# First norm by chunks, second modulation behind the linear attention, ranking spread over the first expert

**Trace summary.** One profiled execution on the slowest core, in us unless ns is written; L12 is line 12 of the kernel. 1 busy time (PEld: TensorE's weight loads), 2 busy tenths in 40 slices (PEclk: granted clock), 3 DMA queues, 4 the chain that ended last, 5 costly groups with the idle time before them and its releaser, 6 DMA issues.

```text
span 2374.5 us, 37409 instructions
## 1 busy us (share of the span) xinstructions
PE 2167.2 (91%) x13952; PEld 1873.2 (79%) x13952; DVE 1666.9 (70%) x3916; ACT 1227.7 (52%) x2322; POOL 400.0 (17%) x290
## 2 busy tenths in 40 slices
PE   4997896999999999999999999999999789999995
PEld 4785785878887878887887887887887668999995
DVE  4577677777767777767777677677677763666675
ACT  3333333656555555555555555555555443666662
POOL 1102222000100100100000000010000006566772
PEclk7998997999999999999999999999999889999998
DMA  7000001000000000000000000000000112455654
GB/s 218 1 2 11 15 15 36 1 1 1 19 1 1 19 1 1 19 1 1 19 1 1 1 19 1 1 18 1 1 1 1 35 43 101 141 180 185 201 189 156
DMA packets 70105, 98.44 MB, mean 41 GB/s; under 512 B 6460, under 2 KB 60735, under 8 KB 69952
## 3 DMA queue, kind: packets, MB, share of 16 engines
q1 hardware_dynamic: 66208, 87.95, 11.8%
q0 software_dynamic: 3744, 8.43, 1.0%
HBM read 79.77 MB, written 18.43 MB: 41 GB/s over the span
## 4 chain that ended last, share of the span: by engine, by line
PE 67%; DVE 16%; issue 7%; DMA 4%; ACT 3%; POOL 3%; SPq 1%; DVEq 0%; ACTq 0%; POOLq 0%
PE bank L1914 57%; PE bank L2326 6%; DVE x L1505 4%; DVE pT_lo L1476 3%; POOL egu_lo L851 2%; DMA raw_gu<-in_gu_dram 1%; DVE zT_lo L1483 1%; POOL parts L860 1%; DVE prob L1456 1%; PE bank L2005 1%; DMA parts<-ys,xg 1%; DVE QT_lo L1430 1%; PE bank L2024 1%; ACT QT_hi L1819 1%; DMA wmod<-in_wmod_dram 1%
## 5 line engine op out<-in xcount | busy, mean ns | idle before, releaser
L1867 ACT ACTIVATE pT_hi<-bank 128x512 fp32r<-128x512 f32 (+3 forms) x640 | 326.6, 533 | 414.9 <-PE bank L2326 414.7
L1476 DVE TENSOR_TENSOR pT_lo<-bank,pT_hi 128x512 fp32r<-128x512 f32 (+3 forms) x640 | 378.1, 607 | 118.8 <-ACT pT_hi L1867 105.8
L1839 ACT ACTIVATE prob<-prob,nmax 128x1024 f32<-128x1024 f32 (+7 forms) x384 | 343.0, 895 | 76.9 <-DVE nmax L1464 76.6
L1456 DVE TENSOR_SCALAR_CACHE_REDUCE prob<-bank 128x512 f32<-128x512 f32 (+2 forms) x576 | 322.0, 594 | 0.0
L2326 PE MATMUL bank<-ident,prob 128*128 128x128 f32 x2176 | 321.3, 273 | 0.0
L2326 PEld LDWEIGHTS bank<-ident,prob 128*128 128x128 f32 x2176 | 265.6, 141 | 55.0 <-issue 0.4
L1914 PE MATMUL bank<-pT_hi,V_hi 128*128 128x512 f32 (+3 forms) x640 | 261.9, 409 | 36.8 <-DVE pT_lo L1476 36.5
L1914 PE MATMUL bank<-KT_hi,QT_hi 128*128 128x512 f32 (+3 forms) x640 | 260.3, 407 | 26.6 <-DVE prob L1456 24.9
L1914 PE MATMUL bank<-pT_hi,V_lo 128*128 128x512 f32 (+3 forms) x640 | 235.1, 367 | 0.0
L1914 PE MATMUL bank<-KT_hi,QT_lo 128*128 128x512 f32 (+3 forms) x640 | 233.6, 365 | 0.0
L1914 PE MATMUL bank<-KT_lo,QT_hi 128*128 128x512 f32 (+3 forms) x640 | 233.3, 365 | 0.0
(11 more groups left out here) (335 smaller groups left out, 5153.5 us busy)
## 6 DMA issues: line engine op xcount, KB each, us to landing
raw_gu<-in_gu_dram SPq DMA_DIRECT2D x48, 704.0 KB, 4.3
raw_dn<-in_down_dram SPq DMA_DIRECT2D x24, 640.0 KB, 4.2
rows<-blank SPq DMA_DIRECT2D x1, 5934.0 KB, 30.1
xg<-rows SPq DMA_DIRECT2D x23, 258.0 KB, 2.8
part<-parts SPq DMA_DIRECT2D x8, 512.0 KB, 7.1
wmod<-in_wmod_dram SPq DMA_DIRECT2D x2, 1536.0 KB, 9.7
x<-in_x_dram SPq DMA_DIRECT2D x4, 512.0 KB, 9.1
wkq<-in_w_k_dram SPq DMA_DIRECT2D x16, 128.0 KB, 2.2
```

The lines of the kernel that those rows point to most:

```text
L1456: ins = dve.tensor_scalar(p[:, at0 + c * CH:at0 + c * CH + n], b[:, 0:n], 1.0, LOWEST, ALU.mult, ALU.max, accum_out=p[:, at0 + width + c:a ...
L1476: dve.tensor_tensor(pT_lo[:, s, r0:CH], bank[S_RING + s][:, r0:CH], pT_hi[:, s, r0:CH].bitcast(F32), ALU.subtract).then_inc(s_plo, 1)
L1839: return act.activation(p, p, ACT.Exp, bias=nmax[:, q, r:r + 1], accum_out=rsum[:, half, q, r:r + 1])
L1867: act.activation(pT_hi[:, s, r0:CH], bank[S_RING + s][:, r0:CH], ACT.Copy).then_inc(s_phi, 1)
```

**Old kernel.**

- time, median of 3 (us): 2373.79 (2371.79 to 2379.3)
- the profiled execution's own time (us): 2376.48
- its span (us): 2374.5
- TensorE matmul busy: 2167.2 us, 91%
- VectorE busy: 1666.9 us, 70%
- ScalarE busy: 1227.7 us, 52%
- GpSimd busy: 400.0 us, 17%
- mean granted TensorE clock: 0.968
- chain that ended last: PE 67%, DVE 16%, issue 7%, DMA 4%, ACT 3%, POOL 3%

**Task.**

```python
x = L0_attn_x                                     # (1, 2048, 256), float32
mod = _silu(L0_c) @ L0_wmod                       # six rows: sa, ca, ga, sb, cb, gb; |ga|, |gb| at least 0.25
h = layernorm(x) * (1 + ca) + sa
x = x + ga * linear_attention(h)                  # 16 heads of 16, block decay, rms norm, gate u, W_out
h = layernorm(x) * (1 + cb) + sb
x = x + gb * mixture0(h)                          # 8 experts of 96, each token in its top 2
mod = _silu(L1_c) @ L1_wmod                       # the second modulation, from weights alone
h = layernorm(x) * (1 + ca) + sa
x = x + ga * softmax_attention(h)                 # 16 heads of 128, causal
h = layernorm(x) * (1 + cb) + sb
x = x + gb * mixture1(h)                          # 8 experts of 704, top 2, and a base expert
```

**Patch.** The first norm becomes a function of its own that takes statistics, square roots and normalised rows by chunks of four tiles; the least-gates clamp comes last. The second modulation's matmuls come behind the linear attention on TensorE, and ScalarE copies its results out; its buffers are kept through the attention, whose `vt`, `kd` and second mask buffer move elsewhere. The slope loads go from SyncE's queue to ScalarE's. In the first mixture the down product uses 96 rows in place of 128, the memsets of the padding are gone, and the ranking is cut in two around the front of the first expert's second chunk, with that expert taken out of the loop. In the second mixture the lo part of gate and up goes from GpSimd to VectorE. The core of the diff:

```diff
-        kd = sb("kd", [P, 2, D], where=st)
-        by_wmod = wmod[:, :, :].rearrange("p k n -> p (k n)")
-        AM = H0 * P
-        amat = [sb("amat", [P, HG, 2 * G0, P], where=st)[:, :, :, :],
-                by_wmod[:, 0:AM].rearrange("p (r j m) -> p r j m", r=HG, j=2 * G0)]
-        vt = by_wmod[:, AM:AM + 4 * D].rearrange("p (a n) -> p a n", a=2)
+        kd = wkvu[:, 0, 0:2 * D].rearrange("p (a n) -> p a n", a=2)
+        amat = [sb(f"amat{n}", [P, HG, 2 * G0, P], where=st) for n in range(2)]
+        vt = wqk[:, :, :].rearrange("p k n -> p (k n)").rearrange("p (a n) -> p a n", a=2)
...
+        MODULATION = KB * 6 * D + 2 * KB + KB * P + 4 * D + 64
+        sb("modulation_kept", [P, MODULATION], where=st)
...
-            sp.dma_start(nslope[:, :], slope.rearrange("h a b -> (a b) h").to_broadcast([P, H0])).then_inc(a_loaded[3], 16)
-            with nc.allow_non_contiguous_dma(reason="one slope for each head"):
-                for r in range(HC):
-                    sp.dma_start(nslope_s[r * D0:(r + 1) * D0, :],
-                                 slope[r::HC].rearrange("h a b -> (a b) h").to_broadcast([D0, G0])).then_inc(a_loaded[4], 16)
...
-            pool.wait_ge(mod_step, 10)
-            pool.memset(vt, 0.0).then_inc(a_sel, 1)
             pool.wait_ge(a_exp, H0)
             pool.affine_select(out=decay[:, :, :, :].rearrange("p r g m -> p (r g) m"),
                                in_=decay[:, :, :, :].rearrange("p r g m -> p (r g) m"),
                                compare_op=ALU.is_ge, fill=0.0, base=0,
                                pattern=[[0, H0], [1, P]], channel_multiplier=-1).then_inc(a_sel, 1)
+            pool.wait_ge(a_loaded[0], 16)
+            pool.tensor_copy(wqk_hi[:, :, :], wqk[:, :, :]).then_inc(a_split, 1)
+            pool.wait_ge(a_split, 2)
+            pool.tensor_tensor(wqk_lo[:, :, :], wqk[:, :, :], wqk_hi[:, :, :].bitcast(F32), ALU.subtract).then_inc(a_split, 1)
+            pool.wait_ge(a_split, 3)
+            pool.memset(vt, 0.0).then_inc(a_sel, 1)
+            pool.wait_ge(a_loaded[1], 16)
+            pool.tensor_copy(wkvu_hi[:, :, :], wkvu[:, :, :]).then_inc(a_split, 1)
+            pool.wait_ge(a_split, 4)
+            pool.tensor_tensor(wkvu_lo[:, :, :], wkvu[:, :, :], wkvu_hi[:, :, :].bitcast(F32), ALU.subtract).then_inc(a_split, 1)
+
+            pool.wait_ge(mod_step, 5)
...
-                low, pad = routing[0][3], F_L[0]
+                low = routing[0][3]
                 pool.memset(low[:, :, :], 1.0).then_inc(m_zero, 1)
-                for zeroed, b in enumerate((mdn[pad:P, 0, :], hid_hi[pad:P, :, :].bitcast(F32), hid_lo[pad:P, :, :].bitcast(F32))):
-                    pool.wait_ge(m_zero, zeroed + 1)
-                    pool.memset(b, 0.0).then_inc(m_zero, 1)
-                pool.wait_ge(m_zero, 4)
+                pool.wait_ge(m_zero, 1)
...
-                def rows_ready(n):
+                def rows_ready(n, at):
 
                     pool.wait_ge(e_y, n(2, 4))
+                    pool.tensor_tensor(mark[:, at], one[:, :], one[:, :], ALU.mult)
...
                 def slot(u, i=None):
 
-                    if u < TILES - 1:
-                        next_lo(0, half_of(u + 1), number(u, i))
                     if u >= 2:
-                        rows_ready(number(u - 2, i))
-                    if u < TILES - 1:
-                        next_lo(1, half_of(u + 1), number(u, i))
-                    if u >= 2:
+                        rows_ready(number(u - 2, i), slice(u - 2, u - 1) if i is None else bass.ds(i * EVERY + (u - 2), 1))
...
+            def first_norm():
+
+                xh, hfb = mo(0)
+                first = work.at() + 2
+
+                def moments(c):
+                    at, done = slice(c * TC, (c + 1) * TC), 9 * c + TC
+                    statistics(0, range(c * TC, (c + 1) * TC))
+                    dve.wait_ge(n_step[0], done)
+                    dve.tensor_tensor(msum[:, at], stats[:, at, 1], stats[:, at, 4], ALU.add).then_inc(n_step[0], 1)
+                    dve.tensor_tensor(mdif[:, at], stats[:, at, 1], stats[:, at, 4], ALU.subtract).then_inc(n_step[0], 1)
+                    dve.tensor_tensor(vsum[:, at], stats[:, at, 2], stats[:, at, 5], ALU.add).then_inc(n_step[0], 1)
+                    dve.wait_ge(n_step[0], done + 3)
+                    dve.tensor_tensor(mdif[:, at], mdif[:, at], mdif[:, at], ALU.mult).then_inc(n_step[0], 1)
+                    dve.tensor_scalar(msum[:, at], msum[:, at], 0.5, None, ALU.mult).then_inc(n_step[0], 1)
+                    dve.wait_ge(n_step[0], done + 4)
+                    dve.scalar_tensor_tensor(vsum[:, at], mdif[:, at], D / 4, vsum[:, at], ALU.mult, ALU.add).then_inc(n_var, 1)
+
+                def normalised(c):
+                    at = slice(c * TC, (c + 1) * TC)
+                    dve.wait_ge(n_std[0], c + 1)
+                    dve.reciprocal(rstd[:, at], rstd[:, at]).then_inc(n_inv, 1)
+                    dve.wait_ge(n_inv, c + 1)
+                    dve.wait_ge(n_step[0], 9 * c + 9)
+                    if c >= 2:
+                        dve.wait_ge(work_full, first + KB * (c - 1))
+                    for t in range(c * TC, (c + 1) * TC):
+                        dve.tensor_scalar(xh[:, kept(0, t), 0:D], x[:, t, :], msum[:, t:t + 1], rstd[:, t:t + 1],
+                                          ALU.subtract, ALU.mult).then_inc(n_xhat[0], 1)
+
+                def turned(c):
+                    for k in range(KB):
+                        u, cut = c * KB + k, slice(c * CH, (c + 1) * CH)
+                        dve.wait_ge(work_free, work.next() + 1)
+                        dve.tensor_tensor(h_lo[:, k, cut], hfb[:, u % 4, :], h_hi[:, k, cut].bitcast(F32), ALU.subtract).then_inc(n_lo[0], 1)
+
+                wide(0)
+                moments(0)
+                moments(1)
+                normalised(0)
+                columns_out()
+                moments(2)
+                normalised(1)
+                gates_out()
+                moments(3)
+                normalised(2)
+                turned(0)
+                normalised(3)
+                for c in range(1, NC_):
+                    turned(c)
+                least_gates(0)
...
+                    if T == NT // 2:
+                        wide(1)
...
-                for _ in ranks(n, done):
-                    pass
-                for _ in shares(n, done):
-                    pass
+                ranked = ranks(n, done)
+                next(ranked)
...
-                rounds = (T - 1) // 2
+                rounds = (T - 2) // 2
                 front(0, 0, 0)
+                for _ in range(4):
+                    next(ranked)
+                front(0, 0, 1)
+                for _ in ranked:
+                    pass
+                for _ in shares(n, done):
+                    pass
+                back(0, 0, 0)
+                columns(1)
+                least_gates(1)
+                for c in range(1, NC_):
+                    front(*((0, 0, c + 1) if c < NC_ - 1 else (1, 1, 0)))
+                    back(0, 0, c)
...
+                    def next_lo(k):
+
+                        if i is None and u == 0 and k == 0:
+                            dve.wait_ge(e_glo, KB)
+                        dve.wait_ge(e_ghi, n(2, k + 3))
+                        dve.tensor_tensor(egu_lo[half_of(u + 1)][:, k, :], raw_gu[:, k, :], egu_hi[half_of(u + 1)][:, k, :].bitcast(F32),
+                                          ALU.subtract).then_inc(e_glo, 1)
...
+                        if x_ < KB and more:
+                            next_lo(x_)
...
-            statistics(0, range(NT))
-            modulation(0)
-            norm(0, NT)
             tables()
-            modulation(1)
+            first_norm()
             linear_attention()
+            work.fixed += 2
...
+            def first_norm():
+
+                _, hfb = mo(0)
                 work.fixed += 2
+                for c in range(NC_):
+                    at = slice(c * TC, (c + 1) * TC)
+                    act.wait_ge(n_var, c + 1)
+                    act.activation(rstd[:, at], vsum[:, at], ACT.Sqrt, scale=1.0 / D, bias=eps_ln[:, :]).then_inc(n_std[0], 1)
+                act.wait_ge(mod_step, 1)
+                for u in range(NC_ * KB):
+                    k, at, cut = u % KB, work.next(), slice(u // KB * CH, (u // KB + 1) * CH)
+                    scale, shift = cols[0][:, 1, k:k + 1], cols[0][:, 0, k:k + 1]
+                    act.wait_ge(work_full, at + 1)
+                    if u >= 4:
+                        act.wait_ge(n_lo[0], u - 3)
+                    act.activation(hfb[:, u % 4, :], bank[at % WORK][:, :], ACT.Identity, scale=scale, bias=shift)
+                    act.activation(h_hi[:, k, cut], bank[at % WORK][:, :], ACT.Identity, scale=scale, bias=shift).then_inc(work_free, 1)
+
+            def modulation_out():
+
```

(91 more changed lines are left out.)

**Predicted.** TensorE was taken to carry the chain of waits for most of the span. The terms 20 + 0 + 5 + 10 = 35 us less, with a little for the second norm, gave about 2337 us, range 2316 to 2354.

**After the run.** Run time went down by 1.1%.

| kernel | median (us) | runs | range (us) | ratio to before, 95% interval |
|---|---|---|---|---|
| before | 2374.76 | 4 | 2371.79 to 2379.3 | |
| changed | 2348.63 | 4 | 2347.72 to 2351.11 | 0.9893 (0.9875 to 0.991) |

The change takes off 26.1 us by the medians, 1.07% with an interval of 0.9 to 1.25%. The span of the profiled execution went from 2374.5 to 2346.2 us.

What follows compares the result with a forecast made beforehand.

Steps and rivals of the forecast that it cites:

- the start: Before the attention's first projection: it starts near 40 in place of 58.23, about 18 us gained, plus 2 from GpSimd's masking.
- the ranking: First expert of the mixture: VectorE's 10 us of ranking, spread over that expert, are partly hidden; 5 us gained.
- the routed experts: Routed tiles: with GpSimd's subtractions on VectorE the stretching stops and TensorE's gaps shrink; 10 us gained, at most 16.
- the stretch between attention and mixture: The second modulation costs TensorE about 11 us there, beside the second norm's VectorE work, which loses two memsets; taken as even.
- I expect it to end 4 to 6 us sooner: First norm: with the clamp last and statistics by chunks it ends 4 to 6 us sooner; first projection starts near 40.
- The 2 us that I gave for GpSimd's mask: Start of the attention: 2 us gained as GpSimd's masking no longer stands in front of ScalarE's first eviction.
- Spread over the first expert, the same 10 us are partly hidden: First expert: VectorE's 10 us of ranking are partly hidden, though that expert still waits for VectorE; 5 us gained.
- The strongest way to a slower kernel: Routed experts: VectorE, with 12.7 us of work in a 13.6 us tile, becomes the limit; time near 2402 us.
- The 2.5 us a tile: Routed experts limited by VectorE: 2.5 us more in each of 22 tiles gives back 55 us.

**Why the prediction was right in direction and size, and where its steps were off.**

I forecast 2337 us, 1.6% less, in a range of 2316 to 2354; the kernel took 2348.63 us against 2374.76, 26.1 us less where I had counted 37. The direction and the range held. Of its four terms the start and the ranking were too large, the routed experts and the stretch between attention and mixture too small, and the sum hid part of that.

**The main cause.** Most of the gain, 16 to 17 of the 26.1 us by the medians, is one part of the change: the lo part of the routed experts' gate and up weights went from GpSimd to VectorE. With that part undone the kernel took 2365.36 us; the kernel before with that part alone took 2359.8 us against 2375.97. I had said that VectorE's other subtractions would stop being stretched and that TensorE's gaps would shrink. The mechanism was right: VectorE's 128x512 subtraction fell from 1.55 to 0.69 us on the mean, TensorE's 12.6 us of waiting for `tok_lo`, VectorE's subtraction on the next tile's tokens, between 2040 and 2310 us vanished, and the tile's period went from 13.64 to 12.93 us. I had read the 1.48 us of that subtraction as if all of them were stretched; in the trace 47 of 69 took 0.69 us and 22, one a tile, mostly 3.31, and it is that one which made TensorE wait. The size was off: I counted 10 us, at most 16. The routed periods alone gave 15.5 us in the trace, where TensorE had been idle for 14.5, and the stretch that holds the base expert and the first routed tile gave 4.3 more, which I had not looked at, before the tail gave 1.4 back.

**The start, counted at 20 us, gave 10.7.** The step that failed was "I expect it to end 4 to 6 us sooner": the norm, taken by chunks with the gate clamp last, was to end by about 40 us, and the attention's first projection to start then. Moving the second modulation out of the way did take away the 13.5 us that stood between norm and projection: TensorE's projection now starts when ScalarE has written the norm's last piece. But VectorE's last subtraction of the norm ended at 48.2, where it had ended at 44.8: the norm itself got 3.4 us later. Before, VectorE did its clamp while GpSimd split the attention's weights, and the clamp took the blows (one instruction there took 3.52 us, and 0.43 where nothing was beside it). With the clamp moved behind, the normalising stands there, and took 5.39 us in place of 1.38, and a tiny addition 3.27 in place of 0.17. With GpSimd's two subtractions left out the projection started at 42.13 in place of 47.50 and the time fell 4.9 us. That leaves 2 us to the forecast 40. In the trace ScalarE's first square root runs only at 20.76, behind the slope loads and 16 exponentials, which the change put ahead of the norm, and VectorE stands idle for it for 4.2 us; I had put no term on that, and no run isolated it. The 2 us that I gave for GpSimd's mask no longer standing before ScalarE's first eviction were not gained there: the first `qT`, which is that eviction, comes 4.33 us behind the first projection matmul, where it came 4.57 us behind it, as the projection's first matmuls now take 0.63 us each and not 0.39. The rest of the linear attention was 1.9 us shorter, which is within what its unchanged code varies by.

**The second modulation behind the attention, taken as even, gave 3.0.** It occupies TensorE from 192.6 to 201.3, 8.7 us and not the 11 that I took, while VectorE makes the second norm's statistics. That norm had been held up by two memsets of GpSimd of 3.51 us each, which went with the padding. The stretch from the attention to the router's scores is 24.0 us in all four profiles without the memsets and 27.0 and 27.1 in the two with them; the memsets' share was not isolated by a run of its own.

**The spread ranking, counted at +5, gave nothing.** The step that failed: "Spread over the first expert, the same 10 us are partly hidden". The stretch of mixture and third norm became 4.2 us longer. With the ranking whole again ahead of the first expert the kernel took 2347.18 us, not distinguishable from 2348.63, and the stretch was 2.7 us shorter. VectorE has the 10 us of ranking to do before TensorE can run freely either way, and in the changed kernel it has more: 2.2 us of columns and gates of the second modulation right before the piece that TensorE waits for last, and GpSimd's split of the next expert's weights beside the ranking, beside which its 1.23 us passes took 1.5 to 1.7. TensorE ran two pieces early and then waited three times, 8.9 us in all against 6.6 before. How the 2.7 us divide among these was not isolated. The other 1.5 us of the 4.2 lie, by the traces, in the first 10 us of TensorE's unbroken run: with the ranking whole again it got through 42 matmuls there at a mean granted clock of 0.66 of full speed, where the kernel before did 47 at 0.80, behind the same wait. Why the clock was lower stays open.

**The strongest way to a slower kernel** was VectorE as the limit of the routed experts, with 12.7 us of work in a tile. It did not come: VectorE was busy for 223.7 of 284 us, 10.2 us a tile of 12.9, because the subtractions that it took over replaced time that it had spent blocked. My 12.7 added the new work to a busy time that was itself inflated. The 2.5 us a tile by which I made that path slower came from no row: 12.7 us of work in a tile of 13.6 would still have fitted.

**What to carry to other kernels.**

When two engines hold each other up, count a move between them with the stretched instructions at their free length: the move here added 3.2 us of work a tile to VectorE and took off about 2.6 us of blocking, so its load rose from 9.6 to 10.2 us a tile. A mean duration can be two kinds of instruction: look at the shortest and the longest as well, since one blocked instruction a tile is enough to hold up the engine behind it. When an in-order engine's work is reordered, look at what its neighbour does in those same microseconds: what is moved away may have been absorbing the collisions, and whatever takes its place pays. Spreading a serial piece over a stage gained nothing here, where the engine that does it had no slack, though the engine that waits for it had.

**What the runs showed of the hardware.**

An addition of 128x4 elements on VectorE took 3.27 us beside a GpSimd subtraction of 3.42 us and 0.17 us without it: the price of that collision was set by the neighbour's instruction, not by its own. Even a GpSimd memset held VectorE: in the kernel before, a 128x16 `tensor_scalar` took 2.19 us and a cast of 128x16 2.88 us beside the two memsets of 3.51 us. A subtraction of 128x1408 that took GpSimd 3.66 us takes VectorE 1.62 us. The down product took as long on 96 rows as on 128 (172 or 173 matmuls in 30 us either way). Behind a wait of 6.55 us TensorE's mean granted clock over the next 10 us was 0.80 and 0.81 in two kernels with the old mixture and 0.66 in the one with the ranking whole again but all else changed; with the ranking spread it was 0.71 to 0.72 in three.
